# Message sums of a graph layer: gathered rows and pick matrices as fp16 halves

## The diff under test

h is split in two fp16 halves: ScalarE copies the product out of PSUM as the high half, VectorE subtracts it from the product for the low half, and both are stored as one row of 512 fp16 numbers, 1 KB as before. The products of h use two banks in turn. The weight of a slot is split likewise, and VectorE makes two fp16 picks per column. TensorE forms high pick x high row, high pick x low row and low pick x high row in one bank; low x low is left out. Node numbers are sorted with their bits flipped, so that empty slots get an index beyond the last node, and the gather skips them; the row buffers are cleared once beforehand.

```diff
@@ -52,6 +52,8 @@
 AHEAD = 3
 BIG = 32768.0
 HIGH = 2048.0
+FLIP = (1 << 14) - 1
+assert NODES <= FLIP
 EARLY = 4
 SMALL = ("int", "part", "high", "low", "pieces", "part2", "slot2")
 EROWS = 2 * P
@@ -109,7 +111,7 @@
 
 
 def gnn_moe(nc, x, src, dst, edge_weight, gw, gb, gamma, beta, wr, br, w1, b1, w2, b2, out):
-    h_rows = nc.dram_tensor("h_rows", (NT * P, D), F32).ap()
+    h_rows = nc.dram_tensor("h_rows", (NT * P, HL), F16).ap()
     sorted_in = [nc.dram_tensor(f"sorted_{n}", (NROWS, WORDS), F32).ap() for n in ("even", "odd")]
     expert_in = nc.dram_tensor("expert_in", (ZERO_AT + EROWS, ROW), I32).ap()
 
@@ -152,10 +154,10 @@
         bins16 = sb("bins16", [P, COLS], F16)
         pieces = recs_f[:, 0:2 * COLS].bitcast(F16).rearrange("p (f t) -> p f t", f=4)
         gidx = recs_f[:, 0:SLOTT].bitcast(I32)
-        near, weight = (recs_f[:, k * SLOTT:(k + 1) * SLOTT] for k in (1, 2))
+        near, whigh, wlow = (recs_f[:, SLOTT + k * SLOTT // 2:SLOTT + (k + 1) * SLOTT // 2].bitcast(F16) for k in range(3))
         back = recs_f[:, 3 * SLOTT:3 * SLOTT + 4 * P * 2].rearrange("p (s n r f) -> p s n r f", s=2, n=2, f=2)
         assert 3 * SLOTT + 8 * P <= 4 * COLS
-        h_out = recs_f[:, 4 * COLS - LT * D:4 * COLS].rearrange("p (k d) -> p k d", k=LT)
+        h_out = recs_f[:, 4 * COLS - LT * D:4 * COLS].bitcast(F16).rearrange("p (k d) -> p k d", k=LT)
         relu = recs_f[:, 2 * COLS:2 * COLS + OCT * NT // 2].bitcast(F16).rearrange("p (c b) -> p c b", c=OCT)
         pieces_at = 2 * COLS + OCT * NT // 2
         pieces2 = recs_f[:, pieces_at:pieces_at + GCOLS * 4].bitcast(F16).rearrange("p (t f w) -> p t f w", f=4, w=2)
@@ -228,7 +230,7 @@
         own_group = work[:, 0:GROUPS * GROUPS // 2].bitcast(F16)
         place = work[:, OCT * P:OCT * P + OCT * SLOTS // 2].bitcast(F16).rearrange("p (c n) -> p c n", c=OCT)
         moved = work[:, OCT * P + OCT * SLOTS // 2:].bitcast(F16).rearrange("p (s c f n) -> p s c f n", s=2, c=OCT, f=4)
-        pick = work[:, 0:4 * P].rearrange("p (s n) -> p s n", s=4)
+        pick = work[:, 0:4 * P].bitcast(F16).rearrange("p (s w n) -> p s w n", s=4, w=2)
         rows = sb("rows", [P, PER, D])
 
 
@@ -242,6 +244,7 @@
         ex_h = rows_flat[:, 0:8 * EROWS].rearrange("p (s n) -> p s n", s=2)
         ex_y = rows_flat[:, 8 * EROWS:12 * EROWS].rearrange("p (s h n) -> p s h n", s=2, h=2)
 
+        row16 = rows_flat.bitcast(F16).rearrange("p (k n) -> p k n", k=PER)
         hist_hot = [rows_flat[:, k * (OCT * NT // 2):(k + 1) * (OCT * NT // 2)].bitcast(F16)
                     .rearrange("p (b c) -> p b c", b=NT) for k in range(OCTS)]
         zeros = rows_flat[:, PER * D - FILLW:PER * D]
@@ -355,7 +358,7 @@
         s_x = [sem(f"s_x{k}") for k in range(LT)]
         s_st, s_aggr, s_std, s_rstd, s_nshift, s_init = (sem(n) for n in (
             "s_st", "s_aggr", "s_std", "s_rstd", "s_nshift", "s_init"))
-        s_norm, s_T, s_nT, s_h, s_hc, s_hst = (sem(n) for n in ("s_norm", "s_T", "s_nT", "s_h", "s_hc", "s_hst"))
+        s_norm, s_T, s_nT, s_h, s_hc, s_hl, s_hst = (sem(n) for n in ("s_norm", "s_T", "s_nT", "s_h", "s_hc", "s_hl", "s_hst"))
         s_back, s_sumd, s_backT = sem2("s_back"), sem("s_sumd"), sem("s_backT")
         s_word, s_wgt, s_recs_done = sem("s_word"), sem("s_wgt"), sem("s_recs_done")
         s_now, s_biased = sem("s_now"), sem("s_biased")
@@ -439,7 +442,7 @@
                         n = TAIL if isinstance(i, int) and i == ROUNDS - 2 and k == LT - 1 else P
                         sp.dma_start(xin[0:n, k, :], x_rows[bass.ds((LT * (i + 1) + k) * P, n), :])\
                             .then_inc(s_x[k], 16)
-                sp.wait_ge(s_hc, LT * i + LT)
+                sp.wait_ge(s_hl, LT * i + LT)
                 sp.dma_start(h_rows[bass.ds(LT * i * P, LT * P), :].rearrange("(k p) d -> p k d", p=P),
                              h_out[:, :, :]).then_inc(s_hst, 16)
 
@@ -582,6 +585,7 @@
 
             pool.wait_ge(s_hst, 16 * ROUNDS)
             pool.wait_ge(s_recs_done, 1)
+            pool.wait_ge(s_cleared, 1)
 
             def gather_step(i):
                 for sub in range(2):
@@ -592,7 +596,7 @@
 
                             held(pool, "pool", s_sum, PER * step_ - PER + k + 4)
                         pool.indirect_dma_start(
-                            out=rows[:, k, :], out_offset=None, in_=h_rows[:, :],
+                            out=row16[:, k, :], out_offset=None, in_=h_rows[:, :],
                             in_offset=bass.IndirectOffsetOnAxis(ap=now_i[:, sub, k:k + 1], axis=0),
                             bounds_check=NODES - 1, oob_is_err=False).then_inc(s_row[k], 16)
 
@@ -730,10 +734,12 @@
             def ln_h(i, k):
                 n = LT * i + k
                 pe.wait_ge(s_nT, n + 1)
-                if not (is_first(i) and k == 0):
-                    pe.wait_ge(s_hc, n)
+                if k >= 2:
+                    pe.wait_ge(s_hl, n - 1)
+                elif not is_first(i):
+                    pe.wait_ge(s_hl, n - k)
                 for c in range(KD):
-                    last = mm(bank[5][:, 0:D], normedT[:, c * P:(c + 1) * P], gw_sb[:, c, :],
+                    last = mm(bank[5 + 2 * (k % 2)][:, 0:D], normedT[:, c * P:(c + 1) * P], gw_sb[:, c, :],
                               start=(c == 0), stop=(c == KD - 1))
                 last.then_inc(s_h, 1)
 
@@ -761,6 +767,7 @@
                         if b:
                             ln_h(i, k)
 
+            pe.wait_ge(s_b1c, 1)
             turns(pe, sort_turn)
             jumps(GROUPS - 1, 1)
             for k in range(OCTS):
@@ -769,8 +776,7 @@
             for q in range(PARTS):
                 pe.wait_ge(s_sumd, q + 1)
                 if q >= 2:
-                    pe.wait_ge(s_word, 4 * (q - 1))
-                    pe.wait_ge(s_wgt, q - 1)
+                    pe.wait_ge(s_word, 5 * (q - 1))
                 for f in range(2):
                     last = nc.tensor.transpose(bank[4 + 2 * f + q % 2][:, 0:P], back[:, q % 2, 0, :, f], ident[:, :])
                 last.then_inc(s_backT, 1)
@@ -782,12 +788,14 @@
                 for sub in range(2):
                     for k in range(PER):
                         n = PER * (2 * i + sub) + k
-                        pe.wait_ge(s_pick, n + 1)
+                        pe.wait_ge(s_pick, 2 * n + 2)
                         pe.wait_ge(s_row[k], 16 * (2 * i + sub + 1))
                         if not (is_first(i) and sub == 0 and k < 4):
                             pe.wait_ge(s_acc, n - 3)
-                        mm(bank[k % 4][:, 0:D], pick[:, k % 4, :], rows[:, k, :],
-                           start=True, stop=True).then_inc(s_sum, 1)
+                        for m, (w, at_) in enumerate(((0, 0), (0, D), (1, 0))):
+                            last = mm(bank[k % 4][:, 0:D], pick[:, k % 4, w, :], row16[:, k, at_:at_ + D],
+                                      start=m == 0, stop=m == 2)
+                        last.then_inc(s_sum, 1)
 
             rounds(pe, STEPS // 2, sum_step)
 
@@ -909,7 +917,7 @@
                 if k == 0 and not is_first(i):
                     act.wait_ge(s_hst, 16 * i)
                 act.wait_ge(s_h, LT * i + k + 1)
-                a.copy(h_out[:, k, :], bank[5][:, 0:D]).then_inc(s_hc, 1)
+                a.copy(h_out[:, k, 0:D], bank[5 + 2 * (k % 2)][:, 0:D]).then_inc(s_hc, 1)
 
             def sort_turn(i):
                 for b in range(2):
@@ -988,7 +996,7 @@
 
             for q in range(PARTS):
                 act.wait_ge(s_backT, q + 1)
-                a.activation(weight[:, q * P:(q + 1) * P], bank[6 + q % 2][:, 0:P], ACT.Copy,
+                a.activation(whigh[:, q * P:(q + 1) * P], bank[6 + q % 2][:, 0:P], ACT.Copy,
                              scale=1.0 / HIGH).then_inc(s_wgt, 1)
 
             def std_x1_of(n):
@@ -1090,7 +1098,7 @@
 
 
             v.memset(src_sb[:, :], NT * P).then_inc(s_made, 1)
-            v.memset(dst_sb[:, :], 0).then_inc(s_made, 1)
+            v.memset(dst_sb[:, :], FLIP).then_inc(s_made, 1)
             v.memset(ew_sb[:, :], 0.0).then_inc(s_made, 1)
             link(v.memset(own_group[:, :], 0.0))
             v.memset(own_group[:, 0:GROUPS * GROUPS:GROUPS + 1], 1.0).then_inc(s_made, 1)
@@ -1129,6 +1137,7 @@
             v.tensor_copy(ramp[:, :], ramp_all[:, 0:LOCAL])
             dve.wait_ge(s_edge, 64)
             link(v.tensor_scalar(src_sb[:, :], src_sb[:, :], P - 1, None, ALU.bitwise_and))
+            link(v.tensor_scalar(dst_sb[:, :], dst_sb[:, :], FLIP, None, ALU.bitwise_xor))
             link(v.tensor_scalar(shifted, dst_sb[:, :], PER - 1, 7, ALU.bitwise_and, ALU.logical_shift_left))
             link(v.tensor_scalar(dst_sb[:, :], dst_sb[:, :], 4, None, ALU.arith_shift_right))
             link(v.tensor_copy(pieces[:, 0, :], dst_sb[:, :]))
@@ -1292,6 +1301,13 @@
                                 place[:, :, :].rearrange("p c (n w) -> p c n w", w=2).unsqueeze(2).broadcast_to(shape),
```

(32 more changed lines are left out.)

## What the kernel has to compute

```python
N, E, D = 12500, 200000, 256
def layernorm(x): return (x - x.mean(-1)) / sqrt(x.var(-1) + 1e-5)

h = layernorm(x) @ gnn_weight                      # N x 256
msgs = edge_weight[:, None] * h[src]               # E x 256
x1 = x + segment_sum(msgs, dst, N) + gnn_b         # dst is sorted
xn = layernorm(x1) * gamma + beta
logits = xn @ Wr + br                              # 8 experts, the best 2 are taken
w = softmax(top2(logits))
out = x1 + sum over e of w[:, e] * (gelu(xn @ W1[e] + b1[e]) @ W2[e] + b2[e])
```

## Baseline

| what | value |
|---|---|
| time, median of 3 runs | 4407.1 us (4403.47 to 4413.88) |
| the profiled execution: its time, its span | 4410.42 us, 4408.7 us |
| TensorE busy / VectorE / ScalarE / GpSimd | 3301.9 / 2735.6 / 985.7 / 2497.2 us |
| f32 product of a column (L789, two passes) | 3328 of 636 ns, 1722.9 us busy in all |
| fp16 128x256 product of the experts (L833) | 2544 of 273 ns, 287.2 us busy in all |
| mean granted clock, 1150 to 3350 us | 0.59 |
| mean granted clock, 3700 to 4408 us | 0.95 |

### Its profile

How to read it: one execution, slowest core, us unless ns; L and a number is a source line. 1 busy time by engine, 2 the same in 40 slices (tenths; PEclk the granted TensorE clock), 3 DMA queues, 4 the chain that set the end, 5 groups by cost and what they waited for, 6 DMA issues and landing times. The chain is left out here.

```text
span 4408.7 us, 67570 instructions
## 1 busy us (share of the span) xinstructions
PE 3301.9 (75%) x13868; PEld 1865.2 (42%) x13869; DVE 2735.6 (62%) x7462; ACT 985.7 (22%) x4362; POOL 2497.2 (57%) x2230
## 2 busy tenths in 40 slices
PE   5677888884777787787778778788764438888884
PEld 1233444442333333333333333333323437777773
DVE  7787888888555555555555555555547755666653
ACT  0355655662000000000000000000006634333331
POOL 0022333324777777777777777777755773444442
PEclk9788888887666656656565565655555559999997
DMA  1033251112333333333333333333386334444446
GB/s 67 12 89 110 46 149 33 37 36 42 96 101 100 101 100 101 100 101 100 101 100 100 101 100 101 100 101 100 101 82 218 125 111 81 78 78 78 77 81 152
DMA packets 238200, 406.51 MB, mean 92 GB/s; under 512 B 58843, under 2 KB 171555, under 8 KB 235675
## 3 DMA queue, kind: packets, MB, share of 16 engines
q0 software_dynamic: 139968, 274.33, 27.0%
q1 hardware_dynamic: 90586, 114.49, 8.6%
q10 hardware_dynamic: 7552, 16.78, 1.1%
HBM read 309.04 MB, written 109.19 MB: 95 GB/s over the span
## 5 line engine op out<-in xcount | busy, mean ns | idle before, releaser
L789 PE MATMUL bank<-rows,work 128*128 128x256 f32 x3328 | 1722.9, 636 | 475.9 <-issue 214.0
L594 POOL DMA_INDIRECT rows<-h_rows,now_i x1664 | 1664.2, 1000 | 543.1 <-issue 475.2
L789 PEld LDWEIGHTS bank<-rows,work 128*128 128x128 f32 x3328 | 788.7, 288 | 1409.7 <-DVE work L1399 746.8
L1408 DVE TENSOR_TENSOR acc<-acc,bank 128x256 f32 x1664 | 700.6, 421 | 892.6 <-PE bank L789 878.7
L1399 DVE TENSOR_SCALAR work<-ramp,recs 128x128 f32<-128x128 f32 x1664 | 589.6, 361 | 135.4 <-PE bank L789 118.2
L630 POOL DMA_INDIRECT sums<-rows,node_st x212 | 330.4, 1558 | 397.5 <-DMA sums<-rows,node_st 329.8
L996 ACT ACTIVATE std<-mv,eps 128x14 f32<-128x14 f32 x7 | 2.1, 307 | 2207.0 <-DVE mv L1438 2206.9
L571 POOL DMA_INDIRECT sorted_even<-stage,target_i x70 | 141.5, 2021 | 575.2 <-DVE target_i L1266 534.8
L897 ACT ACTIVATE recs<-bank 128x98 f16<-128x98 f32 x1568 | 369.7, 267 | 278.1 <-PE bank L690 253.8
L833 PE MATMUL bank<-acc,recs 128*128 x2544 | 297.7, 278 | 85.4 <-DVE recs L1638 85.2
L897 ACT ACTIVATION_READ_ACCUMULATOR recs<-bank 128x1 f32 x1568 | 343.2, 223 | 16.4 <-issue 16.4
(11 more groups left out here) (246 smaller groups left out, 3090.5 us busy)
## 6 DMA issues: line engine op xcount, KB each, us to landing
recs<-expert_in SPq DMA_DIRECT2D x106, 260.0 KB, 3.2
rows<-h_rows,now_i POOLq DMA_INDIRECT x1664, 2.8
h_rows<-recs SPq DMA_DIRECT2D x14, 896.0 KB, 4.2
sums<-acc SPq DMA_DIRECT2D x7, 1792.0 KB, 15.9
out_dram<-sums SPq DMA_DIRECT2D x4, 3125.0 KB, 27.1
xin<-in_x_dram SPq DMA_DIRECT2D x97, 128.0 KB, 2.1
acc<-in_x_dram SPq DMA_DIRECT2D x6, 1792.0 KB
rows<-in_L_ffn_W_dram ACTq DMA_DIRECT2D x16, 512.0 KB, 8.4
```

Source lines behind the costliest of these rows:

```text
L594: pool.indirect_dma_start(out=rows[:, k, :], out_offset=None, in_=h_rows[:, :], in_offset=bass.IndirectOffsetOnAxis(ap=now_i[:, sub, k:k + ...
L789: mm(bank[k % 4][:, 0:D], pick[:, k % 4, :], rows[:, k, :], start=True, stop=True).then_inc(s_sum, 1)
L1408: v.tensor_tensor(place, place, bank[k % 4][:, 0:D], ALU.add).then_inc(s_acc, 1)
```

## Forecast, written ahead of the run

The prediction took GpSimd's gathers, 1.305 us per column, to bound the sum stage. With 63 us given and 45 won, 4407 + 18 = 4425 us, range 4350 to 4540.

## Measured

The edit saved 0.79% of the run time.

The changed kernel takes 4373.59 us (median of 6 runs, 4372.59 to 4375.31) against 4408.6 us for the kernel before, measured beside it: ratio 0.9921, 95% interval 0.9908 to 0.9934. It is faster by 35 us, where 18 us slower was forecast; the time lies inside the range of 4350 to 4540 us. The profiled execution took 4374.3 us, its span is 4372.5 us.

The account below looks back on a forecast made before the run.

Parts of the forecast that it names:

- the forecast's sum: Over the whole kernel: 63 us given, 45 us won, so 4407 + 18 = 4425 us.
- GpSimd sets the pace of the gathers: Sum stage: a 1000 ns gather plus 0.305 us of issue makes 1.305 us per column, whatever TensorE does.
- up to 66 us could be won in a window of 2200 us: Sum stage: about 1635 gathers at 1.305 us need 2134 of 2200 us; 45 of the 66 us counted as won.
- the 34.4 us of waits for TensorE: Sum stage: GpSimd's waits for TensorE, 34.4 us, counted within the 45 us won.
- 41 us of subtractions: First stage: VectorE subtracts 128x256 out of PSUM for each of 98 tiles, at 421 ns each, 41 us.
- 14 of waiting: First stage: each of 14 rounds ends with VectorE waiting for the last tile's product and copy, 1 us each.
- some 8 us of small things: Thirteen low weights and one clearing of the rows add about 8 us.
- The fear of VectorE as the new limit: Sum stage: VectorE's 1143 ns per column could, with waits, become the limit; 0.1 us per column would be 166 us.
- The way to the other side that was named: First-stage subtractions fall into VectorE's idle 60 us and cost 15; sum stage reaches GpSimd's floor, winning 60: about 4362 us.

## Review

### Why the prediction was wrong

The main cause of the outcome: the kernel got faster by two side parts of the change, not by the fp16 products. A second PSUM bank for the products of h (node features times gnn_weight, made in the first stage), alone on the kernel before, brought the first stage from 1106.3 to 1076.7 us and the time to 4375.03 us (ratio 0.9933). Skipping empty slots (slots of a column that hold no edge, which all read row 0 before), alone, brought the gap between the last gather and the first dispatch from 64.4 to 45.5 us and the time to 4387.57 us (ratio 0.9962). Both together, with f32 products throughout, took 4362.14 us (ratio 0.9901), where the changed kernel has 4373.59 (ratio 0.9921): the fp16 halves added no gain.

Held against the forecast's sum: the first stage was to lose 63 us and won 12.7, which is the step that turned the sign; the sum stage was to win 45 us by shorter products and won 25.6 (6.3 in the gathers, 19.3 in the gap), by another cause; the rest lost 2.1.

- **That GpSimd sets the pace of the gathers, 1.305 us each, whatever TensorE does: right.** With empty slots skipped, the gathers take 2167 us with f32 and 2168 with fp16 products, 1.303 us for each of the 1663 steps. TensorE's 409 us less work was off the path.
- **That up to 66 us could be won in a window of 2200 us, 45 of them likely, once shorter products take TensorE off GpSimd's path: wrong, and twice.** The window ran from 1150 to 3350 us, but the last gather of the kernel before starts at 3280.4; the 66 us were nearly all the 64.4 us between that and the first dispatch, in which the sums end and the next stage begins. The gathers themselves stood only some 7 us above 1663 x 1.303 = 2167 us. And the 34.4 us of waits for TensorE were not there for the taking: 29 us of them were the ordinary gap of 0.3 us, and the same row rose to 114.0 us in the changed kernel while the pace was at its floor. Only three waits of 1.6 to 1.9 us at the very end held GpSimd up, by 4.2 us beyond that gap. Before a window is set against a floor, it has to begin and end with the instructions that the floor is of.
- **The empty slots were put at nothing, without a reason.** The forecast said that the number of gathers and the bytes of a row stay, and stopped there. In the kernel before, the busy share of the DMA engines rose from 0.36 to 1.00 at the end of the gathers, at fewer GB/s, because the 52 columns without an edge read one row over and over; when those columns read distinct rows in the kernel before, the share stayed at 0.35 and the gap was 46.1 us. The 19.3 us that the change won in the gap came from there: with the skip undone in the changed kernel the gap was 63.2 us again, in spite of the fp16 products. Of the 6.3 us won in the gathers, 4.2 are the three waits above; without the skip the gathers took 2169.0 us with two banks alone and 2169.8 in the changed kernel, so the skip's own share lies between 2 and 7 us. The slice rows of the page already show a hint: GB/s of 101 falls to 82 in the slice in which the gathers end, while the DMA digit rises from 3 to 8.
- **The second bank was put at nothing as well.** This is the step that failed most: 63 us lost against 12.7 won. The forecast counted for the first stage only what is added: 41 us of subtractions, 14 of waiting, some 8 us of small things. The subtractions did take 41.2 us of VectorE, and VectorE waited 42.4 us for ScalarE's copies ahead of them. But TensorE's waits ahead of the products of h fell from 72.7 to 29.2 us with the second bank. VectorE's own wait for TensorE's permuting products stood at 95.1 us before, at 74.3 with two banks and skipping in f32, and at 38.7 in the changed kernel, so that some 36 us of the new work fell into time that was idle before. The stage got 12.7 us shorter. Against two banks with skipping in f32 it is 7.9 us longer, which is what the halves cost in this stage; against two banks alone it is 16.9 us longer, halves, skipping and clearing together. Both come from single traces, and both are far from the 63 us of the forecast: work added to an engine that is busy for 84% of a stretch need not make the stretch longer by as much.
- **The fear of VectorE as the new limit: not borne out.** A pick takes 353 ns in fp16 and took 361 in f32, so the type gave almost nothing, but VectorE is busy 1546.85 us in the 2167.8 us of gathers and has room. The gathers stayed at 999 ns. The Trainium skill ("SBUF — State Buffer", Who interferes with whom) says that VectorE in a two-port mode and GpSimd block one another, and that GpSimd's writing of descriptors can be starved by it. No such delay shows here: a gather took 1000 ns before and 999 with twice as many picks. Whether the picks run in such a mode, no run here shows.
- **The way to the other side that was named, 4362 us by cheap subtractions and a sum stage at GpSimd's floor,** had the right sign, and was right in that much of the subtractions fell into idle time. But it too had 60 us come from the pace of the gathers, which had only 7 to give; that it came within 12 us of the measured time is luck.

What stays open: 16.6 us more behind the first dispatch when the skip is undone in the changed kernel, and 5.4 us in the first stage when banks and skip are put together. Neither touches the main cause, since the four parts of the span are counted separately. That the changed kernel as a whole is slower than the one with f32 products, two banks and skipping is likely by the traces (first stage 7.9 us, rest 5.0 us) but not shown by the times.

### What to carry to other kernels

Price a change part by part, the small ones too: a second buffer in a handshake and the number that stands in unused slots were worth more here than the fast data type in the title. Before taking a window's surplus over a floor for winnable time, look up the first and the last instruction of the loop that the floor is of. Padding that all points at one place should be skipped or spread; here a DMA share that rose while the GB/s fell gave it away.

### What the runs showed of the hardware that I had not expected

- Gathers whose 128 indices all name one 1 KB row kept the DMA engines busy at a share of 0.89 to 1.00 and moved 72 to 79 GB/s; the same gathers with distinct rows needed a share of 0.33 to 0.35 for 97 to 101 GB/s. The longest landing was 21.1 us against 4.0.
- A gather whose slots are all out of bounds costs GpSimd as much as any other: 16 gathers in 20 us with 0 to 2 GB/s, at 15.23 to 15.43 us of busy time, where the kernel before had 16 in 15.43 us at 103 GB/s.
- TensorE's granted clock was 0.60 of full on average over the gathers before and 0.50, the lower of TensorE's two levels (1.2 GHz), over all of them after, where TensorE was busy 1312.00 of 2167.8 us instead of 1707.12 of 2174.1. The gathers, which set the pace, were not slower for it.
